# The causal mask of one-head score tiles: added by VectorE inside the maximum, in place of a mask matmul

## The chip, the cores and the metric

The kernel runs on one core of a Trainium2 chip. The metric is the device time of one execution in microseconds; before the change it is 485.64 us, the median of three runs (482.95 to 488.17 us).

## What is computed

A block of a transformer with adaptive layer norm: attention with 16 heads over a latent of 32 columns with rotary position tables, and behind it a feed-forward network on the half of the tokens that a router picks. Two batches of 1,024 tokens with 128 channels, all in fp32. The part that matters here is the causal softmax:

```python
att = jnp.einsum('bhql,bhkl->bhqk', q_for_k, k_lat) * L ** (-0.5)
causal = jnp.tril(jnp.ones((T, T), dtype=bool))
att = jnp.where(causal[None, None], att, -jnp.inf)
att = jax.nn.softmax(att, axis=-1)
y_lat = jnp.einsum('bhqk,bhkl->bhql', att, v_lat)
```

The kernel computes each score twice. In a first pass the scores stand with the queries on the partitions; their row maxima are taken under the causal mask. In a second pass they stand with the keys on the partitions, the negated maxima come in as two extra rows of the operands, and ScalarE takes the exponential of the finished difference. The mask of the second pass is GpSimd's and isn't touched here.

## The kernel before

The work is cut into eight units (two batches by four groups of four heads). A stage `t` runs from -1 to 7 and has twelve steps. In stage `t` the second pass (scores, exponentials, values) runs for unit `t`, the maxima for unit `t+1`, and the projections, rotations and the staging of operands for unit `t+2`. So stage -1 has no second pass, and stage 7 no maxima. `plan(t)` writes out by hand which tile of the maxima, which projection ("proj", "wqk") and which pair of scores follow each other; TensorE, VectorE and ScalarE all walk through the same list in order.

**The tiles of the maxima** (`MAXES`, 38 for each unit) are (phase, block of 128 queries `i`, half of the keys `part`, first head, heads). A tile fills at most one bank of 512 fp32 columns. Phase 0 has queries 512 to 1,023: tiles 0 to 10 hold the blocks on the diagonal (one tile of four heads by 128 keys, two of two heads by 256, four of one head by 384, four of one head by 512), and tiles 11 to 26 hold the 16 tiles of one head by 512 keys below it. Phase 1 has queries 0 to 511: tiles 27 to 37, in the same shapes as tiles 0 to 10. So tiles 3 to 10 and 30 to 37 are diagonal and have one head: 16 for each unit, 128 in all, 64 of 384 columns and 64 of 512.

**On TensorE** `max_scores` (line 1118) multiplies the queries of one head, as weights, by the keys. On a diagonal tile a further matmul (line 1122) adds the mask to the last 128 columns of each head: the identity as weights, times a bf16 triangle of -1e30 (`maskb`). Its end tells VectorE that the tile is ready (`max_mm`).

**On VectorE** `row_max` (line 825) waits for the tile and takes the maximum of each row into `pm`; its end (`max_done`) frees the bank. After tiles 26 and 37 `row_minima` (lines 835 to 840) joins the parts, negates them and splits them in two; TensorE's `turn` (line 1131) transposes the result, ScalarE copies it (line 507) and sends it to the operands (line 513). `q_low` (line 817) is VectorE's part of the "wqk" jobs: one instruction on a bank and an SBUF tile.

**Banks.** The tiles of the maxima, the projections, the "turn" and "norm" transposes share banks 4, 5 and 7 in the order of the list (and bank 3 in stage -1): each takes the next, and before it TensorE waits until the content three places earlier (four in stage -1) has been read. In a middle stage tile 5 takes the bank of tile 3, tile 6 that of tile 4, tile 8 that of tile 5, "wqk" that of tile 6, tile 9 that of tile 7, tile 10 that of tile 8, tile 11 that of tile 9, and tile 12 that of tile 10.

**Operands.** The keys and queries of a unit go from `parts` to a scratch in DRAM and from there to `stack`; SyncE issues the loads of the keys (`load_keys`) behind both staging stores, and the second half of the keys of unit `t+2` waits for ScalarE's cast (line 482) and GpSimd's difference (line 637) late in stage `t`. The maxima of the next stage can't begin before they have landed.

**The setup** of VectorE (lines 775 and 776) writes the bf16 identity and `maskb`, just before its first rotation (line 950). TensorE waits for `memsets` at 9 before the first tile.

Of the kernel before, what the change touches and what calls it, by code (L numbers as in the profile page):

```python
# [22 lines left out]
ALU = mybir.AluOpType  # L23
# [15 lines left out]
NEG = -3.0e38  # L39
MASKED = -1.0e30  # L40
# [12 lines left out]
def max_width(i, part):  # L53

    return min(512, 128 * (i + 1) - 512 * part)
# [89 lines left out]
def adaln_block(nc, d, out):  # L145
    with ExitStack() as ctx:
        def sb(name, shape, dt=F32):
            return ctx.enter_context(nc.sbuf_tensor(name, shape, dt))

        def sem(name):  # L150
            return ctx.enter_context(nc.semaphore(name))
# [9 lines left out]
        tri = weights[:, 256:384]  # L161
# [3 lines left out]
        cosT, sinT = tables[:, 0:T], tables[:, T:2 * T]  # L165
        identb = sb("identb", [128, 128], BF16)
        maskb = sb("maskb", [128, 128], BF16)
        ones = sb("ones", [128, 128])
        wsplit = sb("wsplit", [SR, 4, 128], F32R)
        bqk = sb("bqk", [128, 1])  # L170
# [15 lines left out]
        pm = [sb(f"pm{p}", [128, 2, 4, G, 2]) for p in range(2)]  # L186
# [48 lines left out]
        ps = ctx.enter_context(nc.psum_tensor("ps", [128, 8, 512], F32))  # L235
# [3 lines left out]
        def work(t, kind, n):  # L239

            banks = (4, 5, 7) if t >= 0 else (4, 5, 7, 3)
            return banks[BANKED[t].index((kind, n)) % len(banks)]
# [18 lines left out]
        def rope_at(u, a, half):  # L261
# [8 lines left out]
        memsets = sem("memsets")  # L270
# [19 lines left out]
        max_mm, max_done, nm_step, nm_done, nm_tr, nmT_done = (sem(n) for n in (  # L290
            "max_mm", "max_done", "nm_step", "nm_done", "nm_tr", "nmT_done"))
# [117 lines left out]
        def _(act):  # L409
# [75 lines left out]
            def exps(t, c, pair):  # L485
                _, q, k, off, w = CHUNKS[c]
                act.wait_ge(score_mm, 2 * NC * t + 2 * c + pair + 1)
                if NC * t + c >= RING:
                    act.wait_ge(pv_mm, NC * t + c - RING + 1)
                nc.scalar.activation(probs[:, c % RING, 2 * pair:2 * pair + 2, 0:w], E[pair][:, :, 0:w],  # L490
                                     ACT.Exp).then_inc(exp_done, 1)
# [197 lines left out]
        def _(dve):  # L689
# [84 lines left out]
                                            ALU.mult).then_inc(wsplit_done, 1)  # L774
            nc.vector.tensor_copy(identb[:], ident).then_inc(memsets, 1)
            nc.vector.tensor_scalar(maskb[:], tri, MASKED, None, ALU.mult).then_inc(memsets, 1)

            def gates():

                for src, dst in ((2, GA), (5, GB)):  # L780
                    g = modc[:, src, :]
                    then(nc.vector.tensor_scalar(sig[:, 8:10], g, 0.25, None, ALU.max))
                    then(nc.vector.scalar_tensor_tensor(out=sig[:, 10:12], in0=g, scalar=-1.0, in1=sig[:, 8:10],
                                                        op0=ALU.mult, op1=ALU.max))
                    then(nc.vector.tensor_scalar(sig[:, 12:14], g, 0.0, 2.0, ALU.is_ge, ALU.mult))
                    then(nc.vector.scalar_tensor_tensor(out=gate[:, dst, :], in0=sig[:, 12:14], scalar=-1.0,
                                                        in1=sig[:, 10:12], op0=ALU.add, op1=ALU.mult))
                then(nc.vector.tensor_tensor(gate[:, GBC, :], gate[:, GB, :], gate[:, CB, :], ALU.mult))
                then(nc.vector.tensor_tensor(gate[:, GBS, :], gate[:, GB, :], gate[:, SBC, :], ALU.mult))
                then(nc.vector.tensor_scalar(gate[:, GB2, :], gate[:, GB, :], cols[:, B2:B2 + 1], None, ALU.mult))  # L790
# [30 lines left out]
            def row_max(t, m):  # L821
                _, i, part, j, heads = MAXES[m]
                v, w = t + 1, max_width(i, part)
                dve.wait_ge(max_mm, NM * v + m + 1)
                nc.vector.tensor_reduce(pm[v % 2][:, i // 4, i % 4, j:j + heads, part],  # L825
                                        ps[:, work(t, "max", m), 0:heads * w].rearrange("p (j n) -> p j n", n=w), AX.X,
                                        ALU.max).then_inc(max_done, 1)
# [141 lines left out]
            for t in range(-1, NU):  # L969
                v = t + 1  # L970
                for c in range(NC):
                    if t == -1 and c == MAPS_AT:
                        gates()
                        output_map()
                    if t == -1 and c == MAPS_AT + 1:
                        output_constant()
                    if t == -1 and c == ROWS_AT + 4:
                        output_map_gated()
                    if c == LAG + 1 and 0 <= v < NU:
                        load_values(v)  # L980
                    for kind, n in STEPS[t][c]:
                        if kind == "max" and 0 <= v < NU:
                            row_max(t, n)
                            if n + 1 in NM_END:
                                row_minima(v, NM_END.index(n + 1))
                        elif kind == "wqk" and t + 2 < NU:
                            q_low(t, n)
                        elif kind == "norm" and t - n >= 0:
                            norm(t - n, n)
                    for kind, k in LATE.get((t, c), ()):  # L990
                        late(kind, k)
# [8 lines left out]
        def _(pe):  # L1000
# [54 lines left out]
            def bank_free(kind, n, u, t=None, bank=None):  # L1055

                bank = work(t, kind, n) if bank is None else bank
                content_read(bank)
                last[bank] = (kind, n, u)
                return ps[:, bank, :]  # L1060
# [46 lines left out]
            def max_scores(t, m):  # L1107

                ph, i, part, j0, heads = MAXES[m]
                v, w = t + 1, max_width(i, part)  # L1110
                st = stack[v % 2]
                k0 = 512 * part
                diagonal = k0 + w == 128 * (i + 1)
                pe.wait_ge(keys_in[part], 16 * (v + 1))
                pe.wait_ge(queries_in[HALVES[ph]], 16 * (v + 1))
                bank = bank_free("max", m, v, t)[:, 0:heads * w].rearrange("p (j n) -> p j n", n=w)
                for j in range(heads):
                    ins = mm(bank[:, j, :], st[0:SR, 0, i // 4, j0 + j, 128 * (i % 4):128 * (i % 4) + 128],  # L1118
                             st[0:SR, 1, part, j0 + j, 0:w],
                             start=True, stop=not diagonal, skip_group_check=True)  # L1120
                if diagonal:
                    ins = mm(bank[:, :, w - 128:w], identb[:],  # L1122
                             maskb[:].rearrange("p (o n) -> p o n", o=1).to_broadcast([128, heads, 128]),
                             start=False, stop=True, skip_group_check=True)
                ins.then_inc(max_mm, 1)
# [9 lines left out]
            def scores(t, c, pair):  # L1135

                _, q, k, off, w = CHUNKS[c]
                st = stack[t % 2]
                if NC * t + c >= 1:
                    pe.wait_ge(exp_done, 2 * NC * t + 2 * (c - 1) + pair + 1)  # L1140
                for n in range(2):
                    j = 2 * pair + n
                    ins = mm(E[pair][:, n, 0:w], st[:, 1, k // 4, j, 128 * (k % 4):128 * (k % 4) + 128],  # L1143
                             st[:, 0, q, j, off:512], start=True, stop=True)
                ins.then_inc(score_mm, 1)
# [200 lines left out]
```

## Time and profile before

| | |
|---|---|
| median of 3 runs | 485.64 us (482.95 to 488.17) |
| the profiled execution | 481.89 us, of it 480.0 us between the first and the last instruction |
| granted TensorE clock, mean | 0.911 |
| TensorE matmuls | 400.8 us busy, 2,354 |
| VectorE | 310.7 us busy, 671 instructions |
| ScalarE | 267.0 us busy |
| GpSimd | 196.3 us busy |

The page's times are those of one execution. A matmul's end is modelled and matmuls are pipelined, so two busy times of matmuls overlap; what a matmul costs the engine is the time between its start and the next one's. The stages -1 to 6 begin at about 60, 105, 147, 187, 227, 267, 307 and 348 us, each with the arrival of a unit's keys.

### The profile page before, as it was taken

How to read it: one execution, taken by the hardware profiler on the slowest of the kernel's cores; microseconds unless marked ns; L12 is line 12 of the kernel's file. 1: busy time of each engine (PE TensorE's matmuls, PEld its weight loads, DVE VectorE, ACT ScalarE, POOL GpSimd, SP SyncE). 2: the span in 40 equal slices, each digit the busy share in tenths (PEclk: the TensorE clock that was granted, in tenths of full speed). 3: DMA queues.
4: the chain of work that ended last, by engine and by line, in shares of the span. 5: the costliest groups of instructions: out<-in, count | busy, mean ns of one | idle time of the engine just before them, and what ended most of it. 6: DMA issues, size and time to landing. Idle time of an engine off the chain costs nothing.

```text
span 480.0 us, 7033 instructions
## 1 busy us (share of the span) xinstructions
PE 400.8 (84%) x2354; PEld 232.4 (48%) x2354; DVE 310.7 (65%) x671; ACT 267.0 (56%) x398; POOL 196.3 (41%) x184
## 2 busy tenths in 40 slices
PE   0884097759999999999999999999799798897595
PEld 0641064435555555455555555555454454375355
DVE  6786178926775875785787587578467841713766
ACT  2354025337657666666865766666654657823370
POOL 8000063435456377566745637556302110116600
PEclk9995555958999999999999999999999979999588
DMA  8159993693476379178547637914830000000011
GB/s 277 71 167 382 258 263 92 224 269 100 132 243 156 132 199 262 68 195 256 146 131 241 158 131 199 262 69 128 256 81 1 1 3 1 1 1 0 1 44 46
DMA packets 25890, 67.80 MB, mean 141 GB/s; under 512 B 2272, under 2 KB 7040, under 8 KB 22624
## 3 DMA queue, kind: packets, MB, share of 16 engines
q1 hardware_dynamic: 23376, 56.25, 39.0%
q10 hardware_dynamic: 2480, 11.11, 8.9%
q8 instruction: 20, 0.33, 0.3%
q14 instruction: 14, 0.11, 0.1%
HBM read 34.84 MB, written 30.41 MB: 136 GB/s over the span
## 4 chain that ended last, share of the span: by engine, by line
PE 54%; DMA 15%; DVE 13%; ACT 6%; issue 5%; POOL 3%; SPq 2%; ACTq 1%; DVEq 0%
PE ps L1118 14%; DMA stack<-operands 12%; PE ps L1157 10%; PE ps L1143 9%; DVE pm L825 4%; PE ps L1104 4%; ACT probs L490 3%; PE ps L1216 3%; PE ps L1207 3%; PE ps L1098 2%; PE ps L1122 2%; POOL parts L637 2%; DMA xs<-in_x 1%; PE ps L1195 1%; DMA s<-stack 1%
## 5 line engine op out<-in xcount | busy, mean ns | idle before, releaser
L825 DVE TENSOR_REDUCE pm<-ps 128x1 f32<-128x512 f32 (+3 forms) x304 | 192.1, 659 | 92.1 <-PE ps L1122 69.9
L490 ACT ACTIVATE probs<-ps 128x1024 f32<-128x1024 f32 (+1 forms) x192 | 152.0, 811 | 80.6 <-PE ps L1143 80.0
L1118 PE MATMUL ps<-stack 96*128 96x512 f32 (+3 forms) x384 | 140.4, 414 | 30.6 <-DMA stack<-operands 21.3
L1143 PE MATMUL ps<-stack 128*128 128x512 f32 (+3 forms) x384 | 116.6, 389 | 2.4 <-ACT probs L490 2.0
L1118 PEld LDWEIGHTS ps<-stack 96*128 96x128 f32 x384 | 72.1, 203 | 94.9 <-issue 77.3
L628 POOL TENSOR_TENSOR rope<-rope,tables 128x512 f32<-128x512 f32 x56 | 71.0, 1277 | 99.7 <-ACT rope L466 99.7
L671 POOL TENSOR_SCALAR_AFFINE_SELECT probs<-probs 128x512 f32<-128x512 f32 x64 | 40.6, 635 | 150.4 <-ACT probs L490 150.4
L1157 PE MATMUL ps<-probs,vu 128*32 128x512 f32 (+3 forms) x768 | 82.4, 502 | 5.0 <-ACT oc L521 5.0
L1143 PEld LDWEIGHTS ps<-stack 128*128 128x128 f32 x384 | 68.1, 197 | 17.9 <-issue 8.5
L466 ACT ACTIVATE rope<-ps,consts 128x512 f32<-128x512 f32 x64 | 43.3, 686 | 32.7 <-PE ps L1098 32.4
L1122 PE MATMUL ps<-maskb,identb 128*128 128x128 bf16 (+2 forms) x176 | 47.6, 270 | 0.0
L630 POOL TENSOR_TENSOR rope<-rope 128x512 f32<-128x512 f32 x28 | 35.7, 1275 | 2.2
L1098 PE MATMUL ps<-s,wsplit 96*128 96x512 f32 x64 | 32.7, 524 | 0.7 <-DMA s<-stack 0.7
L1122 PEld LDWEIGHTS ps<-maskb,identb 128*128 128x128 bf16 x176 | 18.1, 103 | 25.3 <-issue 19.5
L1157 PEld LDWEIGHTS ps<-probs,vu 128*32 128x32 f32 x768 | 15.5, 108 | 22.9 <-issue 10.5
L1104 PE MATMUL ps<-rope,weights 128*128 128x512 f32 x32 | 21.0, 744 | 5.5 <-DVE rope L953 5.5
L817 DVE SCALAR_TENSOR_TENSOR parts<-ps,bqk,parts 128x512 fp32r<-128x512 f32 x16 | 12.0, 750 | 14.6 <-ACT parts L474 14.6
L637 POOL TENSOR_TENSOR parts<-rope,parts 128x512 fp32r<-128x512 f32 x14 | 17.9, 1275 | 3.3 <-ACT parts L482 3.3
L1098 PEld LDWEIGHTS ps<-s,wsplit 96*128 96x128 f32 x64 | 14.4, 226 | 7.7 <-issue 6.8
L474 ACT ACTIVATE parts<-ps,bqk 128x512 fp32r<-128x512 f32 x16 | 11.0, 687 | 12.4 <-PE ps L1104 11.9
L860 DVE RECIPROCAL recd<-ps 128x16 f32<-128x16 f32 x16 | 4.0, 251 | 21.1 <-PE ps L1166 21.1
L1207 PE MATMUL ps<-late,weights 128*128 128x512 f32 x32 | 16.1, 649 | 0.4 <-ACT parts L556 0.4
(134 smaller groups left out, 371.9 us busy)
## 6 DMA issues: line engine op xcount, KB each, us to landing
operands<-parts SPq DMA_DIRECT2D x32, 512.0 KB, 2.8
stack<-operands SPq DMA_DIRECT2D x20, 768.0 KB, 9.2
stack<-operands ACTq DMA_DIRECT2D x12, 768.0 KB, 7.6
operands<-parts SPq DMA_DIRECT2D x32, 256.0 KB, 3.3
s<-q_scratch SPq DMA_DIRECT2D x21, 256.0 KB, 4.4
q_scratch<-stack SPq DMA_DIRECT2D x2, 2048.0 KB, 9.5
xs<-in_x SPq DMA_DIRECT2D x4, 256.0 KB, 7.1
tables<-in_tables SPq DMA_DIRECT2D x1, 1024.0 KB, 10.2
```

Of the source, the lines that this page charges most:

```text
L466: nc.scalar.activation(rope[:, rot, rope_at(u, a, half)], ps[:, prep_bank(u, "proj", n), :], ACT.Identity, bias=bias).then_inc(proj_ev, 1)
L490: nc.scalar.activation(probs[:, c % RING, 2 * pair:2 * pair + 2, 0:w], E[pair][:, :, 0:w], ACT.Exp).then_inc(exp_done, 1)
L628: nc.gpsimd.tensor_tensor(r, r, table[:, n:n + 512], ALU.mult).then_inc(rope_step, 1)
L630: nc.gpsimd.tensor_tensor(rope[:, 0, n:n + 512], rope[:, 0, n:n + 512], rope[:, 1, n:n + 512], ALU.add).then_inc(rope_done, 1)
L671: nc.gpsimd.affine_select(out=p, in_=p, compare_op=ALU.is_ge, fill=0.0, base=0, pattern=[[0, G], [1, 128]], channel_multiplier=-1).then_in ...
L825: nc.vector.tensor_reduce(pm[v % 2][:, i // 4, i % 4, j:j + heads, part], ps[:, work(t, "max", m), 0:heads * w].rearrange("p (j n) -> p j ...
L1098: mm(bank_free("proj", n, u, bank=prep_bank(u, "proj", n)), wsplit[:, 2 * a + rot, :], s8[:, a, 512 * half:512 * half + 512], start=True, ...
L1104: mm(bank_free("wqk", ph, u, bank=prep_bank(u, "wqk", ph)), wqk, rope[:, 0, rope_at(u, 0, half)], start=True, stop=True).then_inc(wqk_mm, 1)
L1118: ins = mm(bank[:, j, :], st[0:SR, 0, i // 4, j0 + j, 128 * (i % 4):128 * (i % 4) + 128], st[0:SR, 1, part, j0 + j, 0:w], start=True, stop ...
L1122: ins = mm(bank[:, :, w - 128:w], identb[:], maskb[:].rearrange("p (o n) -> p o n", o=1).to_broadcast([128, heads, 128]), start=False, sto ...
L1143: ins = mm(E[pair][:, n, 0:w], st[:, 1, k // 4, j, 128 * (k % 4):128 * (k % 4) + 128], st[:, 0, q, j, off:512], start=True, stop=True)
L1157: ins = mm(O[32 * j:32 * j + 32, off:512], vu[t % 2][:, k, j, :], probs[:, c % RING, j, 0:w], start=(k == 0), stop=(c in LAST), skip_group ...
```

## The change

A tile of the maxima that has one head and lies on the diagonal gets no mask matmul. VectorE adds a mask, kept in fp32 as 384 columns of zero and a triangle of -1e30 in 128, to the bank in place, and takes the maximum of each row in the same operation. Of the mask the last `w` columns are used for a tile of width `w`. The two other kinds of diagonal tiles, of four and of two heads, keep the mask matmul. The mask is written in VectorE's setup, by a memset and a scaled copy of the triangle, and VectorE waits for both.

```diff
@@ setup of the tiles
+        mask = sb("mask", [128, 512])
@@ VectorE, setup
             nc.vector.tensor_copy(identb[:], ident).then_inc(memsets, 1)
             nc.vector.tensor_scalar(maskb[:], tri, MASKED, None, ALU.mult).then_inc(memsets, 1)
+            nc.vector.memset(mask[:, 0:384], 0.0).then_inc(memsets, 1)
+            nc.vector.tensor_scalar(mask[:, 384:512], tri, MASKED, None, ALU.mult).then_inc(memsets, 1)
+            dve.wait_ge(memsets, 11)
@@ VectorE, row_max
                 dve.wait_ge(max_mm, NM * v + m + 1)
+                if heads == 1 and 512 * part + w == 128 * (i + 1):
+                    tile = ps[:, work(t, "max", m), 0:w]
+                    nc.vector.tensor_tensor_reduce(out=tile, in0=tile, in1=mask[:, 512 - w:512], scale=1.0,
+                                                   scalar=NEG, op0=ALU.add, op1=ALU.max,
+                                                   accum_out=pm[v % 2][:, i // 4, i % 4, j:j + 1,
+                                                                       part]).then_inc(max_done, 1)
+                    return
@@ TensorE, max_scores
-                diagonal = k0 + w == 128 * (i + 1)
+                diagonal = k0 + w == 128 * (i + 1) and heads > 1
```

## Rows read from the trace of the kernel before

**Rows 1.** The page, part 1: busy time, share and instructions of each engine.
```profile
PE 400.8 (84%) x2354; PEld 232.4 (48%) x2354; DVE 310.7 (65%) x671; ACT 267.0 (56%) x398; POOL 196.3 (41%) x184
```
**Rows 2.** Windows: stretch, length, each engine's busy us (instructions), granted clock, DMA share, GB/s.
```profile
211.15:226.70 15.55, 14.32 (x107) 8.07 (x105) 9.95 (x20) 9.22 (x17) 10.30 (x12) 1.00 0.82 236
226.70:251.15 24.45, 24.01 (x132) 13.17 (x132) 18.46 (x31) 17.94 (x24) 15.82 (x14) 1.00 0.52 143
```
**Rows 3.** Chain that ended last, a middle stage: start us, us, what.
```profile
220.24 6.45 DMA stack<-operands
...
231.83 0.07 PE ps L1122
```
**Rows 4.** Timeline of TensorE, the same stage: start us, us, instruction [idle before <-releaser].
```profile
226.73 0.66 PE L1118 MATMUL ps<-stack 96*128 96x128 f32 x4 [0.37 <-DMA stack<-operands]
...
231.41 0.41 PE L1118 MATMUL ps<-stack 96*128 96x384 f32 x1 [0.20 <-DVE pm L825]
...
232.26 0.40 PE L1118 MATMUL ps<-stack 96*128 96x512 f32 x1
...
232.54 0.48 PE L1118 MATMUL ps<-stack 96*128 96x512 f32 x1
...
236.40 0.39 PE L1118 MATMUL ps<-stack 96*128 96x512 f32 x1
236.63 0.63 PE L1143 MATMUL ps<-stack 128*128 128x512 f32 x2
237.15 0.47 PE L1118 MATMUL ps<-stack 96*128 96x512 f32 x1
```
**Rows 5.** Groups by line and shape, VectorE: count | busy us, mean ns | idle before.
```profile
L825 DVE TENSOR_REDUCE pm<-ps 128x1 f32<-128x512 f32 x192 | 125.2, 686 | 34.4 <-PE ps L1118 16.9 <-PE ps L1122 15.7
L825 DVE TENSOR_REDUCE pm<-ps 128x1 f32<-128x384 f32 x64 | 35.0, 556 | 10.1 <-PE ps L1122 7.9
L817 DVE SCALAR_TENSOR_TENSOR parts<-ps,bqk,parts 128x512 fp32r<-128x512 f32 x16 | 12.0, 750 | 14.6 <-ACT parts L474 14.6
...
L920 DVE TENSOR_TENSOR xs<-ps,xs 128x512 f32<-128x512 f32 x4 | 2.8, 690 | 2.2 <-PE ps L1184 2.2
```
**Rows 6.** Timeline of VectorE, stage -1.
```profile
72.75 0.15 DVE L797 TENSOR_TENSOR yb<-ps,consts 128x1 f32<-128x1 f32 x1
72.81 1.28 DVE L825 TENSOR_REDUCE pm<-ps 128x1 f32<-128x512 f32 x2
```
**Rows 7.** Timeline of VectorE, the middle stage of rows 4.
```profile
230.71 1.79 DVE L825 TENSOR_REDUCE pm<-ps 128x1 f32<-128x384 f32 x3 [0.25 <-PE ps L1122]
...
234.76 0.75 DVE L817 SCALAR_TENSOR_TENSOR parts<-ps,bqk,parts 128x512 fp32r<-128x512 f32 x1 [0.71 <-ACT parts L474]
235.43 0.68 DVE L825 TENSOR_REDUCE pm<-ps 128x1 f32<-128x512 f32 x1
236.31 0.69 DVE L825 TENSOR_REDUCE pm<-ps 128x1 f32<-128x512 f32 x1 [0.20 <-PE ps L1122]
```
**Rows 8.** Windows, stage -1 (columns as in rows 2).
```profile
62.00:66.00 4.00, 4.00 (x15) 2.58 (x14) 2.93 (x5) 1.78 (x3) 2.46 (x2) 0.50 0.97 254
```
**Rows 9.** Chain that ended last, stage -1 and stage 6: mask matmuls at the lower clock.
```profile
64.33 0.13 PE ps L1122
...
386.16 0.13 PE ps L1122
```
**Rows 10.** Timeline of VectorE, setup and stage -1.
```profile
34.53 0.22 DVE L776 TENSOR_SCALAR maskb<-weights 128x128 bf16<-128x128 f32 x1
35.23 1.29 DVE L950 TENSOR_TENSOR rope<-rope,tables 128x512 f32<-128x512 f32 x2 [0.48 <-ACT rope L466]
...
92.58 4.33 DVE L825 TENSOR_REDUCE pm<-ps 128x1 f32<-128x384 f32 x8
```
**Rows 11.** Timeline of TensorE, first tile of stage 0 and tile 32 of stage 6.
```profile
104.75 1.12 PE L1118 MATMUL ps<-stack 96*128 96x128 f32 x4 [3.46 <-DMA stack<-operands]
...
383.15 0.41 PE L1118 MATMUL ps<-stack 96*128 96x384 f32 x1 [2.24 <-DVE pm L825]
```

## The prediction

> **What bounds the kernel now.** First the page's busy times: TensorE's matmuls are busy for 400.8 of 480.0 us, VectorE for 310.7 [rows 1]. That is an average over stages, so next the windows of one middle stage, which the chain of waits cuts in two. From 226.70 to 251.15 us TensorE is busy for 24.01 of 24.45 us at full clock and VectorE for 18.46 [rows 2]: here TensorE sets the time, and what is taken from it counts. From 211.15 to 226.70 us the chain goes another way: last maximum of phase 0, `row_minima`, the turn, ScalarE, GpSimd, the staging stores, and at 220.24 us a load of keys of 6.45 us [rows 3]. TensorE has work meanwhile, but has to wait 0.37 us for that load before the next stage's tile 0 [rows 4]. So what TensorE saves in this stretch lengthens this wait and brings nothing. The reader is to keep this cut in mind: of the 16 tiles that change in a unit, tiles 3 to 10 lie in the first stretch and tiles 30 to 37 in the second.
>
> Last the timelines, for what ties the two engines. TensorE waits 0.20 us for VectorE at tile 6, at 231.41 us [rows 4]: VectorE starts the maximum of tile 4 at 230.71 us [rows 7], ends it 0.56 us later [rows 5], and TensorE goes on 0.14 us after that. Tile 12, at 237.15 us [rows 4], comes 0.15 us after the end of tile 10's maximum (236.31 + 0.69) [rows 7]. So both ends of this exchange are tight.
>
> **What a mask matmul costs.** With it two matmuls of 512 columns start 232.54 - 232.26 = 0.28 us apart, without it 236.63 - 236.40 = 0.23 us [rows 4]: 0.05 us. The chain gives it 0.07 us [rows 3]. I take 0.06 us, and 0.07 us for how much earlier VectorE may start. At the lower clock level (0.50 granted [rows 8], 1.2 GHz) it is 0.13 us [rows 9].
>
> **What the new operation costs.** The trace has no instruction that adds, takes a maximum, writes the tile back into the bank and leaves one column beside it. Call the extra time over the plain maximum d. The maximum of 512 columns takes 0.686 us, the addition of a bank and an SBUF tile 0.690 us, and line 817, two operations on the same kinds of operands, 0.750 us [rows 5]: at the same rate for each column, so 0 to 0.065 us for the body. The result of one column may cost nothing; a one-column instruction holds up the next one by 0.06 us (72.75 to 72.81) and lasts 0.15 us [rows 6]. That bounds d: 0 and 0.065 + 0.15 = 0.22 us. I exclude less than nothing, since the same columns pass at the same rate. I take 0.13 us: line 817 is nearest for the body, and 0.06 us for the column, as nothing follows that reads it at once.
>
> Against this change speaks a rule of the Trainium skill, "VectorE: DVE Perf Modes", section "Two Vector instructions with no wait between them": an operation that also writes out its accumulator is two instructions. With the plain addition and a full 0.15 us behind it, d would be 0.15 us and the sum below -1.9 us; no row here shows it.
>
> **The sum, a middle stage (stages 0 to 5).** Tile 4's maximum starts 0.06 us (tile 3's mask) + 0.07 us (its own) earlier and lasts d longer, so tile 6 moves by -0.13 + d. Behind it TensorE saves the masks of tiles 6, 7 and 8, so "wqk" and VectorE's line 817 move by -0.31 + d. Tile 9's maximum is queued behind line 817 (234.76, then 235.43 us [rows 7]); its end, 236.11 us, moves by -0.31 + 2d, and tile 11, which needs its bank, could start at 236.11 + 0.14 - 0.31 + 2d = 235.94 + 2d, against 236.40 us before: -0.46 + 2d. By TensorE's own work (five masks since tile 6) tile 11 moves by -0.43 + d. Tile 10's maximum (236.31 us) moves by -0.13 + d - 0.24 - 0.07 = -0.44 + d, so tile 12 moves by about -0.45 + 2d; or, if VectorE itself is the limit (tile 9 at 235.43 - 0.31 + d, and 0.60 us + d from start to start; 0.60 is 1.28 - 0.68 [rows 6]), to 235.72 + 2d + 0.69 + d + 0.14 = 236.55 + 3d: -0.60 + 3d. The stage moves by the largest: -0.43 us for d = 0, -0.19 us for 0.13, +0.06 us for 0.22. What follows up to the load of the keys (VectorE's and ScalarE's work, the turn) hangs on these and moves along. Six stages: -2.6, **-1.15**, +0.4 us.
>
> The other eight tiles cost nothing: the load's 0.37 us and the removed 8 x 0.06 us are cover for their late maxima. Without that cover each would cost its d.
>
> **Stage -1.** At the lower clock TensorE is busy without a break until about 66.7 us [rows 8], so five masks give 5 x 0.13 = 0.65 us. From there VectorE is the chain (gates and maxima in one queue until 78 us), so tiles 7 to 10 cost 4d: -0.65, **-0.13**, +0.23 us. The eight tiles of phase 1 follow each other on VectorE without a gap (4.33 us [rows 10]), so +8d, 1 us; behind them the turn waits, but TensorE then idles 3.46 us for the keys [rows 11], which hides it.
>
> **Stage 6.** Here no keys follow. Tiles 3 to 10 have room on VectorE: -0.48 us. From 383.15 us, where TensorE has waited 2.24 us for VectorE [rows 11], it runs at the lower clock, and masks 34 to 37 give 4 x 0.13 = 0.52 us [rows 9]; tiles 32 and 33 lose theirs to the maxima of 30 and 31 in front of tile 34. -1.2, **-0.95**, -0.6 us.
>
> **Setup.** The memset, the scaled triangle and the wait for them stand between line 776 and the first rotation, which has 0.48 us of idle time before it [rows 10]. I estimate 0.6 us for the two by line 776's 0.22 us for 128 columns; the first rotation is queued behind the wait and is late by **+0.1** us.
>
> In all: -0.13 - 1.15 - 0.95 + 0.1 = -2.1 us; by the bounds of d -4.35 and +0.1 us. The profiled execution took 481.89 us and would take 479.8; its sum is small beside the 3.75 us that it lies under the median, so I take the difference over: 485.64 - 2.1 = 483.5 us.
>
> **The rivals.**
>
> *All of TensorE's time comes back.* VectorE's queue would have to hide d, and the keys to land earlier too: 6 x 16 x 0.06 = 5.8 us, with stages -1 and 6 some 7.5 us, 478.1 us. The wait for the keys in every middle stage [rows 4] speaks against it, VectorE's idle 6 of 24.45 us [rows 2] for it. Chance 0.1.
>
> *The new operation takes two cycles for each column* (slower). It reads and writes the same bank, which no row shows. The maxima give 686 - 556 = 130 ns for 128 columns [rows 5], so d would be 0.53 us at 512 and 0.39 at 384 columns. Tile 6 moves by +0.26 us, line 817 by +0.08, tile 10's maximum starts at 235.43 + 0.08 + 0.60 + 0.53 = 236.64 us and tile 12 at 238.00: +0.85 us a stage, 5.1 us. Tiles 30 to 37 bring 3.7 us a stage, of which 1.7 us are covered (15.55 - 14.32 us of TensorE's idle time [rows 2] and eight masks): up to 12 us. With 2.5 us for stages -1 and 6: +7.6 to +19 us, middle 498.5 us. It decides from d = 0.2 us, where -0.60 + 3d turns positive, and is over 1% from about 0.4 us. The even rate of line 817 speaks against it. The Trainium skill has a rule of that kind, "Vector Engine (DVE) Microarchitecture Reference", section "Points that are easy to get wrong": with two sources in SBUF that aren't bf16 such an instruction halves its rate. One source is PSUM here; line 817's 0.750 us [rows 5] shows no halving in that case. Chance 0.15.
>
> *The result column holds the queue* (d between 0.22 and 0.4 us, a wait on the pipe's end at each of the 128): +0.1 to +5 us, some 487 us. Chance 0.13. My forecast has the other 0.62.
>
> **How the numbers follow.** The forecast with both bounds of d is 481.3 to 485.7 us. The runs before differ by 2.7 us to either side, so it reaches down to 479; upwards the held queue takes it to 490. That leaves out the two-cycle case and the lower part of the first rival. **479 to 490 us.** About 1% (4.9 us) is what a measurement of this kernel can tell from no change: faster by more only where nearly all comes back, 0.12; slower by more with the two-cycle case and a little of the held queue, 0.17; within, 0.71.
>
> **What would show it.** The new operation's row: 0.69 to 0.82 us at 512 columns, with or without a one-column row beside it. TensorE's wait at tile 6 grows from 0.20 us, the wait for the keys from 0.37 to about 0.8 us, and a stage shortens from 40.0 to 39.8 us. The line 1122 keeps 48 matmuls. A row of 1.2 us, or waits of TensorE for VectorE of over 1 us a stage, would prove me wrong, as would a stage under 39.3 us.

## The result, and the profile after

The changed kernel takes 486.91 us (median of 20 runs, 483.22 to 493.54), the kernel before beside it 483.19 us (20 runs): a ratio of 1.0059, 95% interval 1.003 to 1.0087. It is slower by 0.6%, some 2.9 us. The forecast was 2.1 us faster; the range of 479 to 490 us holds the time. In versions of both kernels that avoid the side effect described next, the change comes out 0.3% faster, with 0.6% of room to either side: that fits the forecast, but isn't told from zero. The loss comes from a side effect that no step of the prediction has: with 256 fewer TensorE instructions in the program, a packet of the queue that the profile calls the instruction queue (q8) falls into other moments of each stage, and in three stages into the load that TensorE waits for.

Every ratio leaves out runs that took over 1.5% more than their kernel's fastest, and the two profiled executions of the changed kernel (493.54 us here, 490.57 us in e1 below) are such runs, but e6 and f3, which are not, have loads of the same lengths. First the groups by shape on VectorE (line 832 is the new operation, line 837 the plain maximum, as [rows 5]).

```profile
L837 DVE TENSOR_REDUCE pm<-ps 128x1 f32<-128x512 f32 x128 | 83.5, 685 | 19.1 <-PE ps L1130 17.5
L832 DVE CUSTOM_DVE_ANT_0 ps<-ps,mask 128x512 f32<-128x512 f32 x64 | 43.4, 711 | 10.4 <-PE ps L1130 9.9
L832 DVE CUSTOM_DVE_ANT_0 ps<-ps,mask 128x384 f32<-128x384 f32 x64 | 35.2, 573 | 9.3 <-PE ps L1130 8.4
...
L832 DVE DVE_READ_ACCUMULATOR2_ANT pm<- 128x1 f32 x128 | 18.0, 141 | 0.0
```

The operation takes 711 ns at 512 columns against 686 ns for the plain maximum, 573 against 556 ns at 384, and a row of 141 ns for the result column. VectorE's timeline of stage -1 (start, length, instruction) shows what it costs back to back, as [rows 10] did.

```profile
93.79 0.56 DVE L832 CUSTOM_DVE_ANT_0 ps<-ps,mask 128x384 f32<-128x384 f32 x1
94.26 0.14 DVE L832 DVE_READ_ACCUMULATOR2_ANT pm<- 128x1 f32 x1
94.26 0.60 DVE L832 CUSTOM_DVE_ANT_0 ps<-ps,mask 128x384 f32<-128x384 f32 x1
...
98.58 0.19 DVE L847 TENSOR_REDUCE nm<-pm 128x16 f32<-128x32 f32 x1
```

The kernel before, behind the eight maxima of [rows 10]:

```profile
96.94 0.19 DVE L835 TENSOR_REDUCE nm<-pm 128x16 f32<-128x32 f32 x1
```

The eight tiles, up to what follows them, take 98.58 - 93.79 = 4.79 us; before, it was 96.94 - 92.58 = 4.36 us. So d, the extra time of the new operation over the plain maximum, is 0.43 / 8 = 0.05 us: the next operation starts together with the one-column row (94.26 twice).

Now a middle stage whose keys come in time, on TensorE's timeline (tile 0, tile 6, tile 12), as [rows 4].

```profile
187.96 0.66 PE L1130 MATMUL ps<-stack 96*128 96x128 f32 x4 [0.54 <-DMA stack<-operands]
...
192.47 0.42 PE L1130 MATMUL ps<-stack 96*128 96x384 f32 x1 [0.33 <-DVE pm L832]
...
197.90 0.42 PE L1130 MATMUL ps<-stack 96*128 96x512 f32 x1
```

Tile 6 comes 4.51 us behind tile 0 (before 4.68) and tile 12 comes 9.94 us behind it (before 10.42): 0.48 us saved, the time of eight masks at 0.06 us. So the stretch that the change was made for is faster than before. The loss lies at the end of it. Chain of waits and TensorE's timeline, the next change of stage, against [rows 3, 4]:

```profile
220.94 8.39 DMA stack<-operands
```
```profile
229.37 1.11 PE L1130 MATMUL ps<-stack 96*128 96x128 f32 x4 [2.62 <-DMA stack<-operands]
```

The load of the keys takes 8.39 us, not 6.45, TensorE waits 2.62 us for it, not 0.37, and its first matmuls then take 1.11 us, not 0.66. The windows (length, busy us of TensorE, weight loads, VectorE, ScalarE, GpSimd, then granted clock, DMA share, GB/s) say why:

```profile
188.00:193.00 5.00, 4.67 (x31) 3.45 (x32) 3.73 (x10) 4.28 (x6) 4.92 (x5) 1.00 0.99 231
229.40:234.40 5.00, 5.00 (x17) 4.04 (x17) 2.05 (x3) 1.71 (x2) 2.44 (x3) 0.50 0.73 162
```

Behind the wait the clock is at 0.50, its lower level of 1.2 GHz, and TensorE starts 17 matmuls in 5 us in place of 31. The clock is low behind the next three waits as well: at 314.7 us (0.50) and 358.5 us (0.66), after loads of 7.83 and 7.97 us, and at 272.3 us (0.66), after a load of 7.13 us.

Stage lengths from tile 0 to tile 0, out of TensorE's timelines, tell it for the whole kernel (the last column runs from tile 0 of stage 6 to the end; f1 and g1 come below):

| us | -1 | 0 | 1 | 2 | 3 | 4 | 5 | 6 to end |
|---|---|---|---|---|---|---|---|---|
| before | 45.0 | 42.1 | 39.8 | 40.1 | 40.1 | 40.2 | 41.2 | 131.8 |
| after | 46.5 | 41.5 | 39.3 | 41.4 | 42.9 | 42.4 | 43.8 | 133.2 |
| g1, before, packets moved | 46.3 | 42.1 | 40.0 | 39.9 | 39.9 | 40.3 | 40.8 | 128.1 |
| f1, after, packets moved | 45.8 | 41.3 | 39.4 | 39.8 | 39.4 | 39.7 | 39.4 | 131.6 |

### The profile page after: what moved, and what is told of

It is laid out like the page before. It is cut to its first block, busy times and chain, and to the rows that moved or that the text cites. A ratio compares the mean times of both kernels' runs of the same rounds, so it can differ in the third digit from the quotient of the medians.

```text
span 491.7 us, 6908 instructions
## 1 busy us (share of the span) xinstructions
PE 398.5 (81%) x2226; PEld 231.2 (47%) x2226; DVE 315.9 (64%) x801; ACT 267.5 (54%) x398; POOL 197.0 (40%) x184
## 4 chain that ended last, share of the span: by engine, by line
PE 53%; DMA 16%; DVE 12%; ACT 8%; issue 5%; POOL 3%; SPq 2%; ACTq 1%; DVEq 0%
PE ps L1130 14%; DMA stack<-operands 13%; PE ps L1169 10%; PE ps L1155 9%; ACT probs L492 4%; PE ps L1116 4%; DVE pm L837 3%; PE ps L1228 3%; PE ps L1219 3%; PE ps L1110 2%; POOL parts L639 2%; DVE ps L832 2%; DMA xs<-in_x 2%; PE ps L1134 1%; PE ps L1039 1%
## 5 line engine op out<-in xcount | busy, mean ns | idle before, releaser
L1130 PE MATMUL ps<-stack 96*128 96x512 f32 (+3 forms) x384 | 142.8, 423 | 41.8 <-DMA stack<-operands 28.2
L837 DVE TENSOR_REDUCE pm<-ps 128x1 f32<-128x512 f32 (+2 forms) x176 | 115.8, 686 | 78.3 <-PE ps L1134 58.4
L1130 PEld LDWEIGHTS ps<-stack 96*128 96x128 f32 x384 | 75.0, 212 | 114.1 <-issue 85.3
L832 DVE CUSTOM_DVE_ANT_0 ps<-ps,mask 128x384 f32<-128x384 f32 (+1 forms) x128 | 78.4, 642 | 19.7 <-PE ps L1130 18.3
L1155 PEld LDWEIGHTS ps<-stack 128*128 128x128 f32 x384 | 72.7, 202 | 22.4 <-issue 8.5
L1134 PE MATMUL ps<-maskb,identb 128*128 128x256 bf16 (+1 forms) x48 | 18.4, 382 | 0.0
L832 DVE DVE_READ_ACCUMULATOR2_ANT pm<- 128x1 f32 x128 | 18.0, 141 | 0.0
```

The lines of the kernel that those rows point to most:

```text
L832: nc.vector.tensor_tensor_reduce(out=tile, in0=tile, in1=mask[:, 512 - w:512], scale=1.0, scalar=NEG, op0=ALU.add, op1=ALU.max, accum_out= ...
```

## The experiments

Four theories, as the expectations name them. **A**: the keys come late, TensorE waits longer and its clock falls. **B**: VectorE's dearer operation costs the time. **C**: the load is long because ScalarE's load of queries now runs beside it sooner (issued 2.5 us behind the load of the keys, 2.9 us in the kernel before). **D**, formed only after the twelfth run: a packet of the instruction queue falls into the load.

**First runs: the change taken apart.** e1 is the changed kernel again. e2 takes the masks of the one-head tiles from TensorE and gives VectorE nothing (these scores stay unmasked). e3 leaves TensorE's mask matmuls and adds VectorE's operation (the mask is added twice). e4 is the changed kernel with each half of the keys loaded behind its own staging, not behind both.

```diff
e2, in the kernel before
-                diagonal = k0 + w == 128 * (i + 1)
+                diagonal = k0 + w == 128 * (i + 1) and heads > 1
e3, in the changed kernel
-                diagonal = k0 + w == 128 * (i + 1) and heads > 1
+                diagonal = k0 + w == 128 * (i + 1)
e4, SyncE
                 for half in HALVES:
                     stage(u, 1, half)
-                for half in HALVES:
                     if u == 1:
                         load_first_queries(u, half)
                     load_keys(u, half)
```

> The changed kernel itself, beside the others on the same chip. In its first trace VectorE's new operation costs about 0.6 us at 384 and 0.74 us at 512 columns with its one-column row, and a stage in which the keys land after 6.3 to 6.5 us takes 39.3 us (40.0 before); but in four stages the load of the keys took 7.1 to 8.4 us, TensorE waited 1.4 to 2.9 us for it and its granted clock fell to 0.5 for 3.4 to 6.8 us. Theory A (late keys): the time that TensorE saves makes it arrive earlier at a load that doesn't come earlier; the longer wait lets the clock fall. It expects 0.3 to 0.9% over the kernel before, and again falls of the clock at starts of stages. Theory B (VectorE's cost): the time is lost where VectorE runs the new operation; it expects the same ratio, but a longer stretch from tile 0 to tile 26. Theory C (collision): ScalarE's load of the queries now comes 2.5 us after the load of the keys instead of 2.9 and lengthens it; it expects loads of the keys of 7 to 8 us in most stages.

> The kernel before without the mask matmuls of the 128 one-head diagonal tiles, with the plain maximum: the mask of these tiles is left out, VectorE's work is as before. B expects the whole gain, 2 to 4 us under the kernel before, ratio 0.992 to 0.996. A expects no gain: a stage of about 39.2 us where the keys land in time, but the same falls of the clock as the changed kernel, ratio 1.000 to 1.008. C expects the same as A, with loads of the keys of 7 to 8 us.

> The changed kernel with the mask matmuls of the one-head tiles put back: the mask is added twice, so TensorE's work is as before and VectorE's as in the changed kernel. B expects it slower than the changed kernel, ratio to the kernel before 1.008 to 1.015. A expects only VectorE's small cost, a few tenths of a us for each stage where it isn't hidden: ratio 1.000 to 1.006, stages of 40.0 to 40.3 us, and few falls of the clock at starts of stages. C expects 1.000 to 1.006 as well, with loads of the keys as in the kernel before (6.3 to 6.7 us), as ScalarE's load keeps its place.

> The changed kernel, with one change on SyncE: the first half of a unit's keys is loaded before the staging of the second half, not behind it. A expects that the load is issued about 2 us earlier, TensorE no longer waits for it, the clock doesn't fall at the starts of stages, and the gain shows: 7 stages by 0.7 us and the saved waits, 476 to 480 us, ratio 0.982 to 0.992. B expects no more than the removed wait of 0.4 us a stage, ratio 1.000 to 1.005. C expects a gain too, as the load of the queries then comes some 5 us behind that of the keys: 0.985 to 0.995, with loads of 6 us or less.

Measured against the kernel before: e1 486.5 us, 1.0017 (0.9974 to 1.006); e2 483.63 us, 0.9984 (0.9949 to 1.002); e3 485.81 us, 1.0009 (0.9968 to 1.005); e4 470.64 us, 0.9694 (0.9648 to 0.9739). B finds no support: e3 has all of VectorE's cost and loses nothing that can be told, e2 has none of it and gains nothing. It isn't ruled out by these times, since here the changed kernel itself (e1) can't be told from the kernel before, and 0.5% is within e3's interval. e4 is much faster, but that says nothing yet of the change.

**Second runs: the control of e4, C, and the wait.** e5 is e4's edit in the kernel before, e5b is e4 again. e6 lets SyncE issue the second half of the queries behind both loads of keys. e7 fills TensorE's wait with six matmuls into tile 0's bank, which tile 0 then overwrites.

```diff
e6, SyncE, behind load_keys
+                if u >= 2:
+                    sp.wait_ge(score_mm, 2 * (NC * (u - 2) + LAST[1] + 1))
+                    load_first_queries(u, 0)
e7, TensorE, before the wait for the keys
+                if m == 0 and t >= 0:
+                    for _ in range(6):
+                        mm(bank.rearrange("p (j n) -> p j n", n=128), identb[:],
+                           maskb[:].rearrange("p (o n) -> p o n", o=1).to_broadcast([128, 4, 128]),
+                           start=True, stop=True, skip_group_check=True)
```

> The kernel before, with the keys' first half loaded before the staging of the second half, as in the keys-first variant of the changed kernel: the control for it. A expects that with the load out of the way the time between the two is what the change is worth by itself: the 0.7 us by which an undisturbed stage is shorter, in stages 0 to 6, so some 4 to 5 us more than the changed kernel with the same order, 474 to 476 us. B expects the opposite sign or none: not slower than the changed kernel with the same order, 468 to 471 us.

> The changed kernel with the keys first again, beside the control on the same chip. 468 to 472 us as in its first runs; A: 4 to 5 us under the control; B: not under it.

> The changed kernel, with one load moved: the second half of the queries is issued by SyncE behind both loads of the keys, instead of by ScalarE in between. C expects loads of the keys of 6.3 to 6.6 us in nearly all stages, no or one fall of the clock at a start of a stage, stages of 39.3 to 39.8 us and 2 to 4 us under the changed kernel. If only the late arrival counts (A alone), the loads still take 6.3 to 8.4 us, the clock falls in two to four stages, and the time stays within 1 us of the changed kernel.

> The changed kernel, with six matmuls without use (512 columns of bf16, 1.28 us at full clock) ahead of tile 0 in stages 0 to 6, in the place where TensorE waits for the keys. A expects the clock to stay at full through the starts of stages 2 to 6: stages whose load takes 7 to 8.4 us come to 40.5 to 41.5 us instead of 41.4 to 43.8, those with a timely load lose about 0.8 us (40.1). In all between 4 us under and 2 us over the changed kernel. If the falls of the clock cost nothing by themselves, every stage is longer by 0.8 us or more and the whole 4 to 6 us over the changed kernel.

Measured: e5 470.99 us, 0.9769 (0.9726 to 0.9812); e5b 472.0 us, 0.9785 (0.9747 to 0.9823); e6 484.57 us, 1.0045 (1.0012 to 1.0077); e7 478.2 us, 0.9894 (0.9855 to 0.9932). C falls: in e6 the second half of the queries is issued 3.2 to 5.0 us behind the first half of the keys, later than in the kernel before, and that load still takes 6.4 to 8.4 us. Loading the keys first brings 2.2 to 3.1% to either kernel, so it isn't the change's. In it a middle stage takes 39.0 us with the change and 40.0 without (stage 3 of e4 and e5b against e5); but from tile 0 of stage 6 on they take 132.2 and 132.0 us against 128.1, and so the two are level, against A's expectation (4 to 5 us). e7 looked like A's proof.

**Third runs: the controls.** e8 is e7's edit in the kernel before, e8b is e7 again; e9 and e10 are e4 with the edits of e2 (the mask left out) and e3 (the mask added twice).

> The kernel before with the same six matmuls without use ahead of tile 0 in stages 0 to 6: the control for the busy wait of the changed kernel (478.2 us). If the falls of the clock at starts of stages are what the change brings (A), the kernel before, whose profile has none there, gains little or loses: 480 to 484 us, and the changed kernel with the busy wait is 2 to 5 us under it, since its stages are 0.7 us shorter. If the busy wait helps both alike (478 us or less here), the falls aren't the change's doing.

> The changed kernel with the busy wait again, beside its control on the same chip: 476 to 479 us, no fall of the clock at the starts of stages 2 to 6. A: 2 to 5 us under the control.

> Keys first, without the mask matmuls of the one-head diagonal tiles and with the plain maximum (the mask of these tiles is left out): TensorE's saving alone, without any wait for keys. By the start-to-start times a middle stage saves 16 times 0.06, about 1 us, against keys first with all masks (40.0 us): 39.0 us, no longer than the changed kernel's 38.8 to 39.5 if VectorE's cost is hidden. In time: if the clock at the end decides, 470 to 472 us as the other two; if VectorE's cost counts outside the middle stages, 466 to 469 us.

> Keys first, with the new operation on VectorE and the mask matmuls kept (the mask is added twice): VectorE's cost alone. If it is hidden, middle stages of 40.0 to 40.2 us as with the plain maximum, and 471 to 473 us; if it isn't, 40.5 us and more, and 474 to 478 us. In stage -1, where VectorE is the chain, 4 times 0.06 to 0.12 us and more.

Measured: e8 485.94 us, 1.006 (1.0023 to 1.0098); e8b 477.92 us, 0.9866 (0.9809 to 0.9923); e9 469.37 us, 0.9701 (0.9642 to 0.976); e10 476.17 us, 0.9833 (0.9785 to 0.9881). e9 and e10 price the two parts where no load binds: against e5's 40.0 us, stage 3 is 39.3 us without the masks (e9) and 40.3 us with masks and VectorE's operation (e10, whose granted clock there is 0.95, e9's 1.00). So in a middle stage TensorE's masks weigh more than VectorE's d; in the whole times this doesn't show, as e9 is 0.7% below e5 and e10 0.7% above it. But e8 doesn't fit A: TensorE is busy in the wait and the clock doesn't fall in stages 1 to 4, and yet stages 3 to 5 take 41.5, 42.7 and 42.8 us. Its chain shows loads of up to 9.40 us, where e8b has 6.55 to 6.88:

```profile
302.95 9.40 DMA stack<-operands
```

So the load's length changes with matmuls that have nothing to do with it.

**What the loads have beside them.** The DMA view of a window lists the queues (packets, MB, share of 16 engines). Around the 8.39 us of the changed kernel's load (220.9 to 229.4 us), and around the 6.45 us of [rows 3] (220.2 to 226.8 us):

```profile
q1 hardware_dynamic: 523, 1.58, 63.5%
q10 hardware_dynamic: 95, 0.75, 40.6%
q8 instruction: 1, 0.02, 0.6%
```
```profile
q1 hardware_dynamic: 551, 1.81, 96.0%
q10 hardware_dynamic: 17, 0.14, 9.5%
```

A single packet of 16 KB of the instruction queue q8 lies in the long one and none in the short one. (The long one also has more of ScalarE's load of queries, q10, beside it. That doesn't make it long: in f1 below the queries come 2.5 us behind the keys too, and the loads take 6.2 to 6.8 us.) Over the whole kernel the page counts 20 of them before and 19 after, and the trace 4,708 and 4,452 matmuls and weight loads on TensorE: with its semaphore instructions (456), one packet for about every 256 of TensorE's instructions. The change takes 32 of these out of each stage, so from stage to stage the packets fall elsewhere.

In the thirteen traces here that keep the order of the loads (all but e6 and those with the keys first; f1 to g1 below are among them) there are 78 loads of a first half of keys at the ends of stages 0 to 5. Into 27 of them a q8 packet falls, always 2.1 to 3.4 us behind the issue; I call that a hit. They take 7.11 to 9.40 us, mean 8.06. The other 51 have none in their first 6 us: 5.71 to 7.59 us, mean 6.60. So a hit isn't the only thing that lengthens a load: six of the 51 take over 7.1 us, the changed kernel's 7.13 us in stage 3 among them. In e6 three are hit, with 6.79, 7.87 and 8.39 us. The kernel before has one hit (stage 5), the changed one three (stages 2, 4, 5), e7 and e8b none, e8 four. e7's gain over the changed kernel would then come from its added instructions, which move the packets out of the loads. That is a correlation in traces, so the next runs move the packets by work that costs nothing itself.

**Fourth runs: the packets moved by padding.** N matmuls of two columns stand in front of TensorE's first work at 13.0 us, where it idles (for 5.8 us still behind 44 of them): 2N instructions that shift the packets against all that follows. f1, f3 and f4 are the changed kernel with 44, 128 and 100 of them, f2 is the kernel before with 33.

```diff
             pe.wait_ge(const_in, 16)
+            for _ in range(44):
+                mm(ps[0:2, 7, 0:2], ident.bitcast(BF16)[:, 0:2], ident.bitcast(BF16)[:, 0:2], start=True, stop=True,
+                   skip_group_check=True)
             transposes(0)
```

> The changed kernel with 44 matmuls of two columns (88 TensorE instructions with their weight loads) while TensorE waits for its first input; nothing else differs. Theory D (the instruction packets, one for about 256 TensorE instructions, fall into the load of keys and lengthen it): counted in TensorE's instructions the loads of stages 0 to 5 start at 26, 6, 242, 222, 202, 182 of a period of 256 in the changed kernel, and hits were seen between about 148 and 242; the padding moves them to 114, 94, 74, 54, 34, 14: no hit, loads of 6.2 to 6.9 us, no fall of the clock at the start of stages 1 to 6, stages of 39.2 to 39.8 us, about 478 us, 0.984 to 0.991 of the kernel before. Rival (the loads are long for a reason that lies in the order of the loads or of the work): as the changed kernel, 485 to 488 us, ratio 1.00 to 1.01.

> The kernel before with 33 matmuls of two columns in the same place; nothing else differs. Theory D: its loads start at 88 to 148 of the period, with one hit; the padding of 66 moves them to 154 to 214: a packet in each of the six loads, loads of 7.4 to 9 us, waits of TensorE for the keys of 1 to 3 us and falls of the clock, 9 to 15 us more than the kernel before, 492 to 500 us, ratio 1.015 to 1.03. Rival: as the kernel before, ratio 0.998 to 1.003.

> The changed kernel with 128 such matmuls, 256 instructions: a whole period, so the packets stand to the loads as without padding. Theory D: as the changed kernel, hits in the loads of stages 2, 4 and 5, 485 to 489 us, ratio 1.002 to 1.01; the padding by itself costs at most 0.5 us, since TensorE waits there for its first input. If the padding helps by something else than the packets: as the kernel with 44 of them.

> The changed kernel with 100 such matmuls, 200 instructions. Theory D: the loads of stages 0 to 5 start at 226, 206, 186, 166, 146, 126 of the period: four to five hits, loads of 7.4 to 9 us there, 488 to 494 us, ratio 1.008 to 1.02, the slowest of the three paddings of the changed kernel. Rival: as the changed kernel, 485 to 488 us.

Measured, with the hits seen in each trace:

| | median us | ratio to the kernel before | hits forecast | hits seen |
|---|---|---|---|---|
| f1, after, 44 | 478.78 | 0.9926 (0.9883 to 0.9969) | 0 | 0 |
| f3, after, 128 | 488.58 | 1.0089 (1.004 to 1.0139) | 3 | 2 |
| f4, after, 100 | 494.86 | 1.0197 (1.0131 to 1.0262) | 4 to 5 | 5 |
| f2, before, 33 | 496.32 | 1.0258 (1.0191 to 1.0325) | 6 | 6 |

The same changed kernel goes from 478.8 to 494.9 us, and with a whole period of padding (f3, 256 instructions) it is back where it was without any: 1.0089, against 1.0059. f1's ratio is above its forecast of 0.984 to 0.991; its rival, 1.00 to 1.01, is out. The six loads in the chains of f1 and f2:

```profile
139.99 6.63 DMA stack<-operands
...
179.64 6.41 DMA stack<-operands
...
219.07 6.77 DMA stack<-operands
...
258.84 6.45 DMA stack<-operands
...
298.30 6.66 DMA stack<-operands
...
338.16 6.15 DMA stack<-operands
```
```profile
141.16 7.11 DMA stack<-operands
...
181.77 8.15 DMA stack<-operands
...
224.95 8.71 DMA stack<-operands
...
268.66 8.09 DMA stack<-operands
...
310.24 7.88 DMA stack<-operands
...
353.07 8.39 DMA stack<-operands
```

And tile 0 behind the third of them, in f1 and in f2, then the window behind it in each:

```profile
225.88 0.66 PE L1133 MATMUL ps<-stack 96*128 96x128 f32 x4 [1.01 <-DMA stack<-operands]
```
```profile
233.71 0.66 PE L1121 MATMUL ps<-stack 96*128 96x128 f32 x4 [2.63 <-DMA stack<-operands]
```
```profile
225.90:230.90 5.00, 4.68 (x31) 3.48 (x32) 3.72 (x10) 3.87 (x6) 4.92 (x5) 1.00 0.96 224
```
```profile
233.70:238.70 5.00, 4.99 (x27) 3.89 (x27) 2.42 (x4) 2.33 (x3) 3.04 (x3) 0.66 0.66 147
```

D holds, and A is its second half: the hit lengthens the load by some 1.5 us, TensorE's wait grows (at this load from 1.01 us in f1 to 2.62 in the changed kernel, and from 0.31 in g1 below to 2.63 in f2), and behind several of these waits the clock falls for the start of the next stage (0.66 here). e8, where matmuls fill the wait, shows the first half alone: a load of 9.40 us ends a stage of 42.7 us, 2.4 us more than g1's 40.3. A fall adds to it: f2's stages 2 and 3, with hits and a fall at the start of each, take 43.7 and 43.1 us, its stage 4 with a hit but no fall 41.4.

**Fifth runs: what is left.** g1 is the kernel before with 114 such matmuls, which by the count moves the packets out of all its loads; g2 is e4 with 44.

> The kernel before with 114 matmuls of two columns in the setup (228 TensorE instructions): its loads of keys move from 88 to 148 of the period of the instruction packets to 60 to 120. Theory D: no hit (before: one, in stage 5), loads of 6.3 to 6.8 us, no fall of the clock at the start of stages 1 to 6; it gains the one hit, 1 to 1.5 us, ratio 0.996 to 0.999 of the kernel before, and the changed kernel without hits (0.9926) stays some 2 to 3 us below it, which is then what the change is worth by itself. If the padding helps by something else than the packets: 0.99 to 0.993, as the changed kernel with 44 matmuls.

> The changed kernel with its keys loaded first, and with 44 matmuls of two columns in the setup. Theory D: TensorE doesn't wait for the keys there, so the place of the packets doesn't matter in stages 0 to 5 (38.9 to 39.6 us as without padding) and the whole is 469 to 472 us, 0.970 to 0.978. If the 4 us at the end, from tile 0 of stage 6, hang on the place of the packets, that stretch goes from 132 to about 128 us, and the whole to 465 to 468 us.

Measured: g1 481.19 us, 0.9956 (0.9918 to 0.9995), no hit, five loads of 6.3 to 6.6 us and one of 7.28 (its time alone doesn't exclude the rival's 0.99 to 0.993; f3 does). g2 470.47 us, 0.9724 (0.9659 to 0.979), stages 1 to 5 of 38.7 to 39.3 us; its end takes 131.0 us, so this place of the packets brings back at most 1 of the 4 us lost there. e4, e5b and g2, the keys loaded first, at 470.5 to 472.0 us, are the fastest versions of the changed kernel and below both kernels; e5 shows that the order of the loads, not the change, brings that.

## Why the prediction was wrong

**The step that failed.** "So what TensorE saves in this stretch lengthens this wait and brings nothing": the sum took the load that ends the stage at 6.45 us, before and after, and took a removed instruction for its time alone; what its removal does to the load stood at nothing. By being removed, instructions move the packets of the instruction queue, and the load then takes 7.8 to 8.4 us in stages 2, 4 and 5. In ratios: the change with no hit on either side is f1 over g1, 0.9926 / 0.9956 = 0.997, some 1.5 us faster. Clear of its three hits the changed kernel gains 1.3% (1.0059 / 0.9926), 6.4 us; clear of its one the kernel before gains 0.4% (1 / 0.9956), 2.1 us: 4.3 us between them, against the 1.5 us that the change brings. This divides the measured +2.9 us in two, and is no second proof of it. Nor is all of the 0.4% at the hit: in the traces stages 0 to 5 of g1 are 0.5 us shorter than those of the kernel before, and the end 3.7 us. No rival of the prediction had this mechanism.

**The range holds the time by luck.** Its upper part was there for the held queue ("some 487 us"), a d of 0.22 to 0.4 us. With d at 0.05 us that rival is out, and its 487 us and the measured 486.91 have nothing to do with each other.

**The change by itself: near the forecast, but its sign isn't shown.** f1 and g1 were timed apart, each beside its own runs of the kernel before; put together, the two intervals leave 0.997 about 0.006 of room to either side. The forecast of -2.1 us lies within, and so does zero.

- **d** was mis-sized, by my choice between the bounds: 0.13 us taken, 0.05 us measured. The body of 711 ns is 0.025 us over the maximum, and the one-column row overlaps with what follows. The rule of the Trainium skill that I set against the change ("VectorE: DVE Perf Modes", "Two Vector instructions with no wait between them") agrees with the trace: there are two instructions (711 and 141 ns). The 0.15 us that I put on the second was too dear. The two-cycle rival is out (its own sums, 5.1 + 12 + 2.5 us, come to +19.6 us and a middle of 499.2, not 498.5): 711 - 573 = 138 ns for 128 columns, near the plain maximum's 130 ns. The halved rate of the Trainium skill, "Vector Engine (DVE) Microarchitecture Reference" ("Points that are easy to get wrong"), is for two sources in SBUF; with one of them in PSUM these 138 ns show nothing of it.
- **A middle stage**: -0.19 us forecast, -0.43 for d = 0. In f1's stage 3 (tile 0 at 225.88 us, above) tile 12 starts at 235.80 us, 9.92 us behind tile 0, before 10.42: -0.50 us. With the measured d the sum would give only -0.35 us (-0.45 + 2d): it let VectorE hold back part of what TensorE saves, and in the trace all eight masks come back. Stages 0 to 5 of f1 are together 3.9 us below g1's, against the forecast of 1.15 us; that is one trace of each. TensorE's wait at tile 6 grew from 0.20 to 0.33 us, and its wait for the keys without a hit to 0.65 to 1.32 us, as forecast ("about 0.8").
- **"The other eight tiles cost nothing"**: while the keys bind they bring little: of the 0.65 us that a stage of f1 is shorter than one of g1, 0.50 are there at tile 12. Where the keys don't bind (e4, e5b against e5) a middle stage gains 1.0 us, not 0.5.
- **Stage -1 and setup**: -0.13 and +0.1 us can't be judged: the same kernel has 45.0 us there unpadded and 46.3 padded (before and g1), the changed one 46.5 and 45.8.
- **Stage 6**: -0.95 us forecast; from tile 0 of stage 6 on f1 takes 131.6 us and g1 128.1. Windows of stage 6, the middle part and the tail, f1 first:

```profile
344.40:390.00 45.60, 40.11 (x224) 23.44 (x224) 32.97 (x93) 24.82 (x34) 5.07 (x8) 0.89 0.12 28
390.00:440.00 50.00, 43.46 (x338) 25.39 (x337) 15.57 (x49) 30.23 (x43) 11.21 (x13) 1.00 0.01 1
440.00:475.90 35.90, 25.97 (x191) 17.82 (x187) 25.64 (x74) 13.02 (x19) 9.44 (x8) 0.75 0.10 30
```
```profile
348.80:394.40 45.60, 40.78 (x254) 23.39 (x254) 32.17 (x77) 26.54 (x36) 5.08 (x8) 0.96 0.10 25
394.40:441.00 46.60, 40.20 (x267) 23.15 (x266) 13.95 (x40) 28.50 (x42) 9.35 (x12) 1.00 0.00 1
441.00:476.90 35.90, 25.75 (x240) 18.57 (x240) 27.14 (x83) 13.02 (x19) 10.93 (x9) 0.82 0.10 30
```

The clock is lower with the change, in stage 6 (0.89 against 0.96) and in the tail (0.75 against 0.82), where the change does nothing at all. In these two traces most of what the stages gain is given back here. Whether that is the change's is open: the kernel before itself took 131.8 us there and g1 128.1. Open too is how one packet of 16 KB holds up a load of 768 KB by 1.5 us. Its share in the view above, 0.6% of 16 engines over 8.5 us, makes its own time some 0.8 us of one engine (an estimate). If the load waits for that engine, this is about half of the 1.5 us; the traces don't show which engine it is.

## What to carry to other kernels

When a change adds or removes instructions, look at what their count moves: list the packets of the instruction queue against the loads that something waits for, before and after. Where a difference of about 1% can't be explained, pad the engine's start with a few instructions that cost nothing and time both kernels at several paddings; one build of each compares two accidents of placement. A load that an engine waits for in every stage is the thing to mend first: issuing the keys ahead of the second half's staging was worth more than the change, in both kernels.

## What the runs showed of the hardware

- A 16 KB packet of the instruction queue came for about every 256 TensorE instructions. Where it fell 2.1 to 3.4 us behind the issue of a load of 768 KB, the load took 7.1 to 9.4 us, mean 8.06, in place of 5.7 to 7.6, mean 6.60. With such packets moved by padding alone the same kernel took 478.8 to 494.9 us.
- After waits of 1.4 to 3.2 us at the start of a stage TensorE's granted clock was often at 0.50 to 0.66 over the next 5 us (the changed kernel, f2), but not always: behind f2's wait of 2.00 us before stage 4 it was 1.00, and g1 waited 2.04 us before stage 6 and its clock fell only late in that stage.
- An operation of VectorE with a result column is two rows in the trace, 711 and 141 ns, but back to back it cost 0.05 us more than the plain maximum.
